# Graph attention on one core: how finely POOL waits before it gathers into a slot again

**Trace summary.** How to read it: one execution, slowest core, us unless ns; L and a number is a source line. 1 busy time by engine, 2 the same in 40 slices (tenths; PEclk the granted TensorE clock), 3 DMA queues, 4 the chain that set the end, 5 groups by cost and what they waited for, 6 DMA issues and landing times. The chain is left out here.

```text
span 6778.6 us, 133209 instructions
## 1 busy us (share of the span) xinstructions
PE 5200.4 (77%) x31697; PEld 3849.3 (57%) x31697; DVE 4344.0 (64%) x11843; ACT 4149.9 (61%) x8211; POOL 4774.5 (70%) x5033
## 2 busy tenths in 40 slices
PE   2677777777777768787878788868888888888887
PEld 1455555555555545555555555645666666666665
DVE  3266666666666656666666666656676767666665
ACT  0556555555555456666666666656676666676675
POOL 1377777777777577777777777757777777777773
PEclk7888888888888878888888888777888888888888
DMA  6455555555555455555555555545555545555553
GB/s 99 132 148 148 150 148 149 149 147 151 147 151 147 116 152 156 158 157 158 158 157 158 157 158 155 160 124 144 142 147 145 140 143 144 143 141 144 142 148 84
DMA packets 514261, 982.42 MB, mean 145 GB/s; under 512 B 133351, under 2 KB 313105, under 8 KB 513534
## 3 DMA queue, kind: packets, MB, share of 16 engines
q0 software_dynamic: 240336, 676.91, 37.2%
q1 hardware_dynamic: 273198, 296.98, 14.8%
HBM read 926.23 MB, written 47.15 MB: 144 GB/s over the span
## 5 line engine op out<-in xcount | busy, mean ns | idle before, releaser
L833 POOL DMA_INDIRECT gbuf_e<-htab,src_t x4992 | 4741.6, 950 | 1889.4 <-issue 1505.0
L1074 PE MATMUL psum<-gbuf_e,onehot_e 128*128 128x264 f32 (+1 forms) x9984 | 3130.8, 461 | 83.0 <-DVE gbuf_e L1269 82.2
L1074 PEld LDWEIGHTS psum<-gbuf_e,onehot_e 128*128 128x128 f32 x9984 | 2165.5, 228 | 539.3 <-issue 90.7
L1269 DVE TENSOR_TENSOR gbuf_e<-gbuf_e,psum 128x1024 f32<-128x1024 f32 x1248 | 1494.3, 1215 | 210.3 <-ACT psum L873 195.9
L848 ACT ACTIVATE onehot_e<-iota,nd_t 128x128 f32<-128x128 f32 x4992 | 1496.2, 388 | 70.8 <-PE psum L1074 70.5
L1280 DVE TENSOR_TENSOR acc<-acc,psum 128x264 f32 (+1 forms) x2496 | 1062.9, 426 | 672.0 <-PE psum L1074 598.9
L1061 PE MATMUL psum<-a_dst,onehot_t_e 128*128 x14976 | 789.9, 170 | 81.9 <-issue 53.9
L1080 PE MATMUL psum<-ident,alpha_e 128*128 128x128 f32 x312 | 125.9, 403 | 915.2 <-DVE alpha_e L1299 912.1
L1061 PEld LDWEIGHTS psum<-a_dst,onehot_t_e 128*128 128x128 bf16 x14976 | 701.1, 100 | 213.2 <-issue 110.7
L863 ACT ACTIVATE onehot_t_e<-dl_e,pidx 128x2048 bf16<-128x2048 bf16 x312 | 621.4, 1992 | 242.1 <-DMA dl_e<-nd_dram 242.1
L873 ACT ACTIVATE psum<-dif_e 128x128 f32<-128x128 f32 x312 | 87.4, 280 | 1038.4 <-DVE dif_e L1344 999.6
(11 more groups left out here) (250 smaller groups left out, 4895.2 us busy)
## 6 DMA issues: line engine op xcount, KB each, us to landing
dl_e<-nd_dram SPq DMA_DIRECT2D x312, 512.0 KB
gbuf_e<-htab,src_t POOLq DMA_INDIRECT x4992
ea_e<-in_ea_b SPq DMA_DIRECT2D x1664, 16.0 KB
link_e<-link_dram SPq DMA_DIRECT2D x312, 64.5 KB
htab<-row_e SPq DMA_DIRECT2D x98, 132.0 KB
link_dram<-link_s SPq DMA_DIRECT2D x13, 516.0 KB, 17.4
htab<-row_n SPq DMA_DIRECT2D x25, 264.0 KB
own_row_e<-htab SPq DMA_DIRECT2D x49, 132.0 KB
```

Source lines behind the costliest of these rows:

```text
L833: pool.indirect_dma_start(out=gbuf[:, M % SLOTS, t, 0:ROW], out_offset=None, in_=d["htab"][l], in_offset=bass.IndirectOffsetOnAxis(ap=m["s ...
L1074: last = X.matmul(psM[:, step % banks, 0:W], onehot[:, M % 2, t + j, :], gbuf[:, M % SLOTS, t + j, :], start=j == 0, stop=j == J - 1)
L1269: V.tensor_tensor(rows, rows, exP[:, t, :].unsqueeze(3).to_broadcast([P, 4, H, C]), ALU.mult).then_inc(weighted, 1)
```

**Old kernel.**

| what | value |
|---|---|
| profiled execution: time / span | 6780.28 us / 6778.6 us |
| PE busy | 5200.4 us (77%) |
| DVE busy | 4344.0 us (64%) |
| ACT busy | 4149.9 us (61%) |
| POOL busy | 4774.5 us (70%) |
| gathers (line 833, POOL) | 4992, 950 ns each; 1505.0 us of idle time before them put down to issue |
| weighing (line 1269, DVE) | 1248, 1215 ns each |
| sums (line 1074, PE) | 9984 matmuls, 461 ns each |
| mean granted TensorE clock | 0.823 |

**Task.**

```python
alpha = leaky_relu(a_src[src] + a_dst[dst] + a_edge, 0.2)      # a_edge in the first two only
m = segment_max(alpha, dst); ex = exp(alpha - m[dst])
msg = xp[src] * (ex / segment_sum(ex, dst)[dst])[:, :, None]
out = segment_sum(msg, dst)
# after the third: layer norm, then  out + gelu(out @ ffn_w1 + ffn_b1) @ ffn_w2 + ffn_b2
```

**Change tried.** POOL's wait moves into the loop over the tiles. Ahead of tiles 0, 4, 8 and 12 of a macro step it waits for 2, 4, 6 and 8 of the eight sums of the step that used the slot before, each time with a nop behind the wait; before, it waited once, for all eight, ahead of tile 0.

```diff
                 for M in range(MACROS):
-                    if M >= SLOTS:
-                        pool.wait_ge(summed, (M - SLOTS + 1) * S)
-                        pool.nop(nofuse=True)
                     for t in range(G):
+                        if M >= SLOTS and t % 4 == 0:
+                            pool.wait_ge(summed, (M - SLOTS) * S + (t + 4) // J)
+                            pool.nop(nofuse=True)
                         at = M * G + t
                         pool.indirect_dma_start(
```

**Effect.** About level: a run takes 0.30% less time than it did.

The kernel after takes 6756.86 us (median of 7 runs, 6753.99 to 6762.47) against 6777.91 us for the kernel before on the same chip (7 runs): 21 us less, ratio 0.9970, 95% interval 0.9958 to 0.9982. A gain was forecast, but of 58 us.

The account below looks back on a forecast made before the run. The prediction bounded layer 2's gain by POOL's floor (89 us) and VectorE's gather waits (76 us); less replacement waits, mainly on TensorE, about 58 us would come off the kernel before, giving 6720 us, range 6695 to 6758.

Parts of the forecast that it names:

- Layers 0 and 1 gain nothing, and the added waits and nops are free: Layers 0 and 1: POOL bound by issue, one gather every 1.25 us; three more waits and nops a step cost about nothing.
- the feared way to a slower kernel: All layers: 3 x 312 nops at 0.05 us add 47 us, layer 2 returns only 20, ending at 6805; chance of slower 0.03.
- Layer 2's late rows come in time: Layer 2: reuse of the first four tiles 12 gathers or 15 us ahead of the last four covers most late rows.
- The picture behind it: Layer 2: feed-forward steps run slower than the gathers and fill three slots; lighter steps run faster and lack rows.
- Nearly all of POOL's stalls vanish: Layer 2: POOL's stalls of about 5 us, shorter than the 15 us lead, nearly all go; about 89 us real.
- The forecast's 89: Layer 2: POOL's real stall before a slot's first gather, 98.3 us less some 9 us of issue gap (31 times 0.3).
- The lead covers most of the 76 us of gather waits, of which 58 come off the time: Layer 2: VectorE's gather waits, 133.6 us less 57.1 at the start, mostly covered by POOL's lead; about 58 us gained.
- That allowance: Layer 2: other waits, on TensorE above all, replace part of the removed waits, leaving about 58 us of the 76.
- POOL's floor (89 us) and VectorE's waits (76 us) as the bounds: Layer 2: the gain is limited to 89 us by POOL's own floor and to 76 us by VectorE's gather waits.

**Why the prediction was right in kind and wrong in size.**

**The main cause.** POOL's stalls ahead of a whole slot made rows late in layer 2, and the finer wait brings them in time; that gives the 21 us. It gives no more because layer 2 has a floor just under the old time that has nothing to do with late rows. With the gathers of layer 2 left out from macro step 16 of 104 on, the kernel has the same ratio to the one before, 0.9971, as the change has, 0.9970, and the layer takes 2248.1 us against 2244.9 with the gathers. TensorE's work is part of that floor: with about 200 us of matmuls taken off TensorE in that layer the kernel came 56 us further down, to 0.9885 (41 us in the one traced execution). What share VectorE and ScalarE have in it was argued from their waits, not tested.

**Layers 0 and 1 gain nothing, and the added waits and nops are free: right.** They begin and end within 2 us of where they did. The longest wait on a sum in layer 0 is 0.3 us, as before. With eight waits a step instead of four layer 0 took 2121.1 us instead of 2121.9. So the feared way to a slower kernel, 0.05 us a nop, did not occur; no run shows a price of a nop.

**Layer 2's late rows come in time: right.** VectorE's wait for gathers in the steady part of the layer fell from 73.9 us to 0.8. The picture behind it, heavy steps that fill the slots and light steps that run out of rows, holds too: with the gathers left out single steps take 15.5 to 25.4 us, around the 20 us in which POOL issues a step's gathers.

**Nearly all of POOL's stalls vanish: wrong, at no cost.** About 42 us remain of 86. (The forecast's 89 took off the issue gap of 31 waits; the trace counts 40.) A stall of 5 us is shorter than the 15 us of lead that the change gives, but POOL's issue, 20 us a macro step, stays a little faster than the layer with 20.9, so it uses up the lead and meets the full slots again. This chain was argued, not tested; that the rest of the stalls costs nothing was tested, by the kernel without most of layer 2's gathers.

**The lead covers most of the 76 us of gather waits, of which 58 come off the time: wrong, and this is the step that failed.** The prediction took VectorE's wait as time on the path and allowed 18 us for waits on other engines in its place. That allowance was the term too small: from 4700 to 6600 us, 59.5 of the 73 us that VectorE stopped waiting for gathers came back as its wait for TensorE's sums. After 20 of VectorE's 31 waits for gathers TensorE had no idle time ahead of its next transpose of the logits: in one VectorE waited 3.97 us while TensorE ran feed-forward matmuls and sums and reached the transpose without a gap. Only where TensorE had nothing left did a late row hold it up, as in one where it idled 4.63 us; after the other 11 waits it idled 26.5 us in all. TensorE's own wait for the logits was 52.6 us before and 22.0 after, and that fall of 30.6 us, less what other small waits took back, is of the size of the gain. TensorE's wait of 52.6 us stood in the trace before the change; the forecast summed the waits of the engine next to the gathers instead.

The Trainium skill, in Perfetto Trace Analysis, section Optimization Strategies, states the aim in the same sense: keep the matmul engine busy, and work on those engines that block it when it idles. This trace agrees: the gain of 21 us lies nearer to the 30.6 us by which TensorE's wait for the logits fell than to the 73 us by which VectorE's wait for gathers did.

**POOL's floor (89 us) and VectorE's waits (76 us) as the bounds: incomplete.** A third bound was missing, the time of the other engines with rows always there. It lies at the kernel's time after the change: with the gathers left out from step 16 of layer 2 on the kernel took 21.0 us less than the one before, and the change took 21 off.

**What to carry to other kernels.**

When two engines both wait now and then for a shared buffer, do not add up the waits of the engine beside the buffer. Look one engine further, at the one with the most work, and count only the stretches in which it idles because of the late data. Where it can be built, a run that leaves the suspected producer out altogether shows the most that any cure for it could give, before the cure is tuned: here some 21 us, where the waits beside the buffer added up to 76.

**What was not expected of the hardware.**

The three added waits and nops a macro step (and seven, in the experiment) left no mark on POOL, even in layer 0, where it issues gathers back to back: the gap ahead of the next gather stayed at 0.30 us, with or without them. And the end of POOL's 950 ns for a gather is not when the rows are there: VectorE's wait that ended at 5410.63 us ended 1.96 us after the last gather of that step had ended on POOL, and over the 40 waits for gathers from 4500 to 6600 us of the kernel before it was 1.9 to 5.0 us. The Trainium skill, in Perfetto Trace Analysis, section "DMA Instruction — SWDGE (GPSIMD)", says that the profiled end of such an instruction is the end of descriptor generation, not of the data movement; this trace agrees in so far as VectorE's waits end on the DMA's landing, at least 1.9 us after the POOL instruction.
